# One core, nine slots: a 384-column text slot, expert bias products in pairs, a new order of rounds, and the last slot's memory step written out

## The chip, the cores and the metric

The kernel runs on one NeuronCore of one Trainium2 chip, all in float32. The metric is the device time of one execution in microseconds, as a median of several executions. Five engines work side by side: TensorE (PE, with weight loads shown as PEld), VectorE (DVE), ScalarE (ACT), GpSimd (POOL, which here only issues indirect DMAs) and SyncE (SP, which issues DMAs). Each runs its own instructions in order, and waits on semaphores for the others.

## The reference, cut to what matters

```python
h = tok(x)                         # 8 images x 1024 points: 8 sampled points each (4 corners, weighted),
                                   # attention of the point's query over its 8 samples, 8 heads
h = concat([h, txt(...)], axis=1)  # 8 x 77 text tokens: table lookups, projection, layer norm
h = h + attn(layernorm(h))         # the memory step, below
h = h + ffn(layernorm(h))          # 6 experts, top 2 per token, three layers each
def attn(x):
    keys, queries, values = x @ Wk, x @ Wq, x @ Wv
    alr = sigmoid(x @ Wlr + blr) * MAX_ALR
    # loss over ALL tokens: sum(mean((lmm(Ws, bs, keys) - values)**2, -1) * alr)
    gWs, gbs = grad(loss)(Ws, bs)
    nWs, nbs = adamw_step(Ws, gWs), adamw_step(bs, gbs)   # p*(1-LR*WD) - LR*g/(|g|+EPS)
    return lmm(nWs, nbs, queries)
def lmm(Ws, bs, x):                # two layers
    for i in range(2): x = x + silu(x @ Ws[i] + bs[i])
    return x
def ffn(f):
    p = softmax(relu(f @ rw1 + rb1) @ rw2 + rb2);  top_w, top_i = top_k(p, 2)
    e = relu(relu(f @ ew1 + eb1) @ ew2 + eb2) @ ew3 + eb3      # per expert
    return sum(softmax(top_w) * e[top_i])
```

The gradient is a sum over all tokens, so no token's second half of the memory step can begin before the last token's gradient is in.

## The kernel before, in words

Tokens live in nine slots of 128 partitions x 512 columns (`h_all`, `q_all`): slot 0 is text, slots 1 to 8 are the images. A slot holds 8 chunks of 64 features; two chunks stand on the two halves of the partitions after a transpose, so a slot has 4 pairs of 128 columns. Text fills 5 of the 8 chunks; the rest are zeros.

**Image loop** (`Fori` over 8 images, 8 chunks each, L733, L898, L1073, L1395). POOL issues 64 indirect gathers per image (L725), DVE weighs the corners (L1414), PE sums and transposes them (L913) and makes keys and values (L924, L925), DVE does the attention. In the gaps the memory step of the slot before is worked off. Image 8's own memory step has no next image to hide in.

**Last slot** (after the loop). DVE finishes the attention, adds the bias sums (L1241) and the gradients of the slot before (L1246), and normalises (L1458 to L1467). Then the same `mlp_stage` (PE), `mlp_part` (ACT) and `mlp_round` (DVE) as in the loop run one after the other: transpose of `u`; `z1`; its sigmoid; `s1`; `z2` as two products (L816 on `k0`, L817 on `s1`); its sigmoid; `s2`; the residual and the loss factor in `res` and `dp` (L1271 to L1278); `dk` = W2^T dz2; `dz1`; transposes; gradients (L850, L855). `keep_busy(n)` (L864) issues n products whose result nobody reads.

**Update** (`phase23_tensor` L346, `phase23_vector` L540). DVE masks the gradient (L547), one product stacks its four blocks (L351), one maps the first layer's through Wk (L354), and DVE makes the ratio g/(|g|+eps) over all 130 columns (L559 to L563), places four blocks of new weights (L567) and sets `updated`, for which PE and ACT wait.

**Phase 3** (`phase3_tensor`, `phase3_scalar`, `phase3_vector`). Per slot the operations of `c1`: `z1`, `z2` (new layers), `ce` (centring), `va` (variance; products of 2 columns, L382), `rb` (rstd turned onto the columns, L387), `rh`, `lg` (router), `r3` (turned routing weights, L403); their ACT and DVE counterparts (`g1`, `g2`, `s1`, `k1`, `h1`, `s2`, `h2`, `ns`, `u2`, `be`, `se`, `we`, ...). Three tables, `PE_ROUNDS`, `ACT_ROUNDS`, `DVE_ROUNDS`, fix by hand after which part of which round each of them is issued; entry -1 is the lead ahead of round 0. Slot s and expert pair p make unit t = 3s + p. Round t issues, in this order: part 0 of the table; for t-4 divisible by 3 the bias product `eb3` (L434: 12 rows x 512 columns); first half of `l3(t-4)` (L449) and of `l2(t-1)` (L427); `l1(t)` (L415); second halves; parts 1 and 2. `l1` uses the two halves of the array's rows at once, and an `l3` half and an `l2` half that stand next to each other do too. ACT applies the relus (L530, L536), DVE multiplies by the routing weights (L682) that SP has fetched from DRAM (L338) and adds the result to the slot (L690), SP stores it (L328).

```python
c1_part(t, 0)                                            # L460
if t >= 4 and (t - 4) % EPAIRS == 0: eb3((t - 4) // EPAIRS)
if t >= 4: l3(t - 4, 0)
if 1 <= t <= UNITS: l2(t - 1, 1)
if t < UNITS: l1(t)
```

## Time and profile before

| | us |
|---|---|
| median of 3 runs | 879.82 (879.6 to 883.92) |
| the profiled execution | 885.02 |
| its span | 883.2 |
| loop and last attention, to the normalised last slot | 0 to 691.8 |
| last slot's memory step and update | 691.8 to 717.4 |
| phase 3 | 717.4 to 883.2 |

### The profile page before, as it was taken

The page shows a single profiled execution, that of the slowest core. Times are in us where ns is not written, and L with a number is a line of the kernel's source. Part 1 is how long each engine was busy: PE and PEld are TensorE (multiplying, and loading weights), DVE is VectorE, ACT ScalarE, POOL GpSimd, SP SyncE. Part 2 cuts the span into 40 slices and gives each one's busy share as a digit, 9 for nine tenths or more (in the row PEclk, how much of TensorE's full clock was granted, in tenths as well). Part 3 has the DMA queues.
Part 4 walks back from the last instruction along what each step waited for, and adds up shares of the span by engine and source line. Part 5 has one row for each costly group of instructions (what it writes and reads, how often), then busy time and mean ns, then how long its engine had stood idle before and what let it go on. Part 6 is the DMA issues. An engine that isn't in the chain of part 4 may idle for free.

```text
span 883.2 us, 12782 instructions
## 1 busy us (share of the span) xinstructions
PE 667.4 (76%) x3889; PEld 471.0 (53%) x3889; DVE 693.6 (79%) x1709; ACT 321.8 (36%) x828; POOL 498.0 (56%) x526
## 2 busy tenths in 40 slices
PE   5477776676677668867866766677678988999997
PEld 4366575455555656754655556466547654333322
DVE  6697987797888879778978888797789668886644
ACT  1143224134322422342243224223323355765664
POOL 4777777777777777777777777777771000000000
PEclk9587979899899888879999998899899998999999
DMA  7343343334333433433343334333331000363656
GB/s 221 89 156 102 108 150 105 106 102 154 103 105 108 148 106 102 154 103 105 105 150 107 101 110 145 101 107 103 104 105 32 0 1 0 73 150 90 164 133 154
DMA packets 32479, 96.39 MB, mean 109 GB/s; under 512 B 9788, under 2 KB 9868, under 8 KB 31176
## 3 DMA queue, kind: packets, MB, share of 16 engines
q0 software_dynamic: 24896, 67.35, 25.5%
q1 hardware_dynamic: 7344, 28.54, 11.3%
q10 hardware_dynamic: 216, 0.22, 0.1%
q8 instruction: 12, 0.20, 0.1%
q14 instruction: 11, 0.09, 0.0%
HBM read 93.49 MB, written 2.58 MB: 109 GB/s over the span
## 4 chain that ended last, share of the span: by engine, by line
POOL 51%; PE 19%; issue 18%; DVE 8%; ACT 1%; DMA 1%; POOLq 1%; SPq 0%; ACTq 0%; DVEq 0%
POOL gath L725 51%; PE b_kv L415 3%; PE b_v L427 3%; PE b_aux L449 2%; PE b_w L449 1%; DVE gathw L1414 1%; PE b_smp L864 1%; PE b_aux L382 1%; DMA xref<-x_ref 1%; PE b_aux L434 1%; PE b_aux L797 1%; PE b_smp L427 1%; DVE ho L1311 1%; PE b_aux L403 1%; DVE xrefw L1175 0%
## 5 line engine op out<-in xcount | busy, mean ns | idle before, releaser
L725 POOL DMA_INDIRECT gath<-x_pairs,row x512 | 488.2, 953 | 163.3 <-issue 155.4
L1414 DVE TENSOR_TENSOR gathw<-gath,b_w 128x512 f32<-128x512 f32 x256 | 158.7, 682 | 99.0 <-DMA gath<-x_pairs,row 98.5
L913 PE MATMUL b_smp<-w_early,gathw 128*128 128x128 f32 x1024 | 165.6, 315 | 83.5 <-DVE gathw L1414 83.5
L913 PEld LDWEIGHTS b_smp<-w_early,gathw 128*128 128x128 f32 x1024 | 132.0, 160 | 129.4 <-DVE gathw L1414 121.9
L924 PE MATMUL b_kv<-w_late,smpT 128*128 128x128 f32 x512 | 117.4, 316 | 102.4 <-DVE h_all L1317 101.7
L924 PEld LDWEIGHTS b_kv<-w_late,smpT 128*128 128x128 f32 x512 | 90.0, 220 | 119.7 <-issue 103.6
L967 ACT ACTIVATE smpT<-b_smp 128x512 f32<-128x512 f32 x64 | 38.2, 598 | 182.8 <-PE b_smp L913 182.5
L1311 DVE TENSOR_REDUCE ho<-av 128x64 f32<-128x512 f32 x66 | 64.1, 971 | 0.0
L925 PE MATMUL b_v<-w_late,smpT 128*128 128x128 f32 x256 | 60.5, 326 | 0.0
L1101 ACT ACTIVATE prob<-score 128x64 f32<-128x64 f32 x64 | 16.4, 257 | 108.3 <-DVE score L1322 108.3
L925 PE MATMUL b_kv<-w_late,smpT 128*128 128x128 f32 x256 | 52.9, 291 | 0.0
L682 DVE TENSOR_TENSOR gath<-gath,gathw 128x512 f32<-128x512 f32 x54 | 34.9, 687 | 22.2 <-DMA gathw<-rout_out 11.2
L925 PEld LDWEIGHTS b_v<-w_late,smpT 128*128 128x128 f32 x256 | 49.4, 240 | 0.0
L1294 DVE TENSOR_TENSOR qk<-b_kv,qry 128x512 f32<-128x512 f32 x65 | 44.5, 684 | 1.2 <-PE b_v L925 1.2
L1306 DVE TENSOR_REDUCE score<-qk 128x64 f32<-128x512 f32 x65 | 43.9, 676 | 0.0
L925 PEld LDWEIGHTS b_kv<-w_late,smpT 128*128 128x128 f32 x256 | 42.1, 207 | 0.0
L797 PE MATMUL b_aux<-t_uT,w_late 128*128 128x512 f32 x72 | 35.4, 595 | 0.0
L536 ACT ACTIVATE gath<-b_kv,w_late 128x1024 f32<-128x1024 f32 x27 | 30.1, 1116 | 8.3 <-PE b_kv L415 8.3
L415 PE MATMUL b_kv<-q_all,w_late 64*128 64x512 f32 x108 | 31.4, 659 | 0.0
L449 PE MATMUL b_aux<-gath,w_late 64*64 64x512 f32 x108 | 29.7, 625 | 1.7 <-issue 0.8
L427 PE MATMUL b_v<-gath,w_late 64*64 64x512 f32 x108 | 29.6, 625 | 0.0
L427 PE MATMUL b_smp<-gath,w_late 64*64 64x512 f32 x108 | 29.1, 614 | 0.1
(362 smaller groups left out, 1225.5 us busy)
## 6 DMA issues: line engine op xcount, KB each, us to landing
gathw<-rout_out SPq DMA_DIRECT2D x54, 256.0 KB, 5.1
xref<-x_ref SPq DMA_DIRECT2D x9, 1024.0 KB, 5.7
gath<-x_pairs,row POOLq DMA_INDIRECT x512, 2.7
tokens_out<-h_all SPq DMA_DIRECT2D x9, 256.0 KB, 2.0
w_late<-late SPq DMA_DIRECT2D x1, 2089.5 KB, 12.0
w_early<-early SPq DMA_DIRECT2D x1, 424.0 KB, 3.4
rout_out<-xref ACTq DMA_DIRECT2D x9, 24.0 KB
txt_cat<-txt_table,txt_row POOLq DMA_INDIRECT x5, 6.1
```

Of the source, the lines that this page charges most:

```text
L415: last = pe.matmul(e1_bank[:, b * COLS:(b + 1) * COLS], par("ew1")[half[b], p * P:(p + 1) * P], q_of(s)[half[b], :], start=True, stop=True)
L427: last = pe.matmul(e2_bank[x][half[k], :], par("ew2")[half[x], p * C:(p + 1) * C], e1[half[x], t % 2, b * COLS:(b + 1) * COLS], start=True ...
L449: last = pe.matmul(dst[half[k], :], par("ew3")[half[x], p * P + k * C:p * P + (k + 1) * C], e2r[half[x], t % 2, x ^ k, :], start=(x == 1 a ...
L725: pool.indirect_dma_start(dst, None, table, bass.IndirectOffsetOnAxis(ap=index.bitcast(U32), axis=0), engine_sem=index_used).then_inc(done ...
L797: return pe.matmul(dst[:, :], w, src[:, :], start=True, stop=True)
L913: last = pe.matmul(b_smp[:, j * 128:(j + 1) * 128], gathw[:, c % 2, k, j * 128:(j + 1) * 128], ident, is_transpose=True, start=(k == 0), s ...
L924: pe.matmul(b_k[:, cols], smpT[:, c % 2, cols], par("wk2"), start=True, stop=True)
L925: last = pe.matmul(b_v[c % 2][:, cols], smpT[:, c % 2, cols], par("wv2"), start=True, stop=True)
L1294: dve.tensor_tensor(qk[:, :].rearrange("p (n c) -> p n c", n=POINTS), b_k[:, :].rearrange("p (n c) -> p n c", n=POINTS), qry[:, c * C:(c + ...
L1306: raw = step(dve.tensor_reduce(sc.rearrange("p n h -> p (n h)"), qk[:, :].rearrange("p (m d) -> p m d", d=DH), AX, ALU.add))
L1311: summed_values = step(dve.tensor_reduce(ho[:, :], av[:, :].rearrange("p (n c) -> p c n", n=POINTS), AX, ALU.add))
L1414: dve.tensor_tensor(gathw[:, c % 2, :, j * 128:(j + 1) * 128].rearrange("p k (n c) -> p n k c", n=2), gath[:, c % RING, two, :].rearrange( ...
```

## The change

Constants and tiles: `TXT_PAIRS = 3`; slot 0 has `width` 384 and three pairs everywhere in phase 3, its store and its shares too. `mkw2` = Wk W2 is made ahead of the loop (one more product of 128 columns on PE, one more copy on ACT). `stack` and `gmask` go; `stacks` (256 columns) comes. `eb3`'s weights stand twice, on partitions 0 and 32. The routing weights of odd slots land on partitions 32 to 43.

```diff
+        def width(slot):
+            return TXT_PAIRS * 128 if slot == 0 else COLS
+        def base_of(slot):
+            return 32 * (slot % 2)
+        def routT(slot):
+            at = base_of(slot)
+            flat = xref[at:at + ROUT, :, :, :, :].rearrange("p j k n c -> p (j k n c)")
+            return flat[:, (slot % GROUP) * COLS:(slot % GROUP) * COLS + width(slot)]
+        def last_slot_tensor(pe, keep_busy, transpose4, gradients):
...
+            mm(b_aux[2], par("mw1"), T["uT"]).then_inc(made("z1"), 1)
+            mm(z2, mkw2[:, :], T["uT"], stop=False)
+            mm(lr, par("mlr"), T["uT"]).then_inc(made("lr"), 1)
+            mm(v, mvk[:, :], T["uT"], stop=False)
+            pe.wait_ge(sem("s1_ready"), 1)
+            mm(z2, par("mw2"), T["s1"], start=False).then_inc(made("z2"), 1)
+            mm(v, ident, T["s1"], start=False, stop=False)
+            mm(k0, par("mk"), T["uT"]).then_inc(made("k0"), 1)
+            pe.wait_ge(sem("s2_ready"), 1)
+            mm(v, ident, T["s2"], start=False).then_inc(made("v"), 1)
+            keep_busy(4)
+            keep_busy(1)
+            pe.wait_ge(sem("dz2_done"), LAST_SLOT)
+            mm(z2, par("mw2t"), T["dz2"]).then_inc(made("dk"), 1)
+            transpose4(b_aux[2], T["dz2"]).then_inc(made("dz2t"), 1)
...
+            transpose4(b_v[1], T["dz1"]).then_inc(made("dz1t"), 1)
+            mm(v, par("mq"), T["uT"]).then_inc(made("q"), 1)
+            gradients(LAST_SLOT, AUX_B, lambda name: PRIME + SLOTS + 1, lambda name: LAST_SLOT)
+        def last_slot_vector(dve, step, sync, link):
...
+            dve.scalar_tensor_tensor(T["dp"][:, :], T["lr"][:, :], 1.0, b_v[0][:, :], ALU.add, ALU.mult
+                                     ).then_inc(read("v"), 1)
+            dve.scalar_tensor_tensor(T["dz2"][:, :], T["dp"][:, :], full, T["d2"][:, :], ALU.mult, ALU.mult
+                                     ).then_inc(sem("dz2_done"), 1)
+            step(dve.tensor_reduce(bias_sums[:, 1:2], T["dz2"][:, :], AX, ALU.add))
...
         def phase23_tensor(pe, keep_busy):
-            pe.wait_ge(sem("grad_masked"), 1)
-            pe.matmul(b_aux[0][:, 0:258], par("stack"), grad[:, :], start=True, stop=True).then_inc(made("gsum"), 1)
-            keep_busy(2)
+            pe.wait_ge(sem("grad_whole"), 1)
+            for b in range(2):
...
+                pe.matmul(b_aux[1][:, 0:128]..., par("stacks")[:, b * 128:(b + 1) * 128], layers, start=(b == 0), stop=(b == 1))
+            for b in range(2):
+                last = pe.matmul(b_aux[1][:, 128:130], par("stacks")[:, b * 128:(b + 1) * 128], grad[:, 256:258], ...)
+            last.then_inc(made("gsum"), 1)
+            keep_busy(1)
             pe.wait_ge(sem("ghat_done"), 1)
...
-            keep_busy(8)
+            pe.matmul(b_w[:, :], par("mq"), T["uT"][:, :], start=True, stop=False, skip_group_check=True)
+            for j in range(PAIRS):
...
+            last.then_inc(made("hq"), 1)
             pe.wait_ge(updated, 1)
...
                 elif name == "z2":
                     pe.wait_ge(k1_done, n)
+                    pe.wait_ge(updated_deep, 1)
...
-                if t >= 4 and (t - 4) % EPAIRS == 0:
-                    eb3((t - 4) // EPAIRS)
+                if t >= 4 and (t - 4) % (2 * EPAIRS) == EPAIRS - 1 and (t - 4) // EPAIRS < SLOTS - 1:
+                    eb3((t - 4) // EPAIRS, False)
+                    eb3((t - 4) // EPAIRS + 1, True)
+                if t == LAST + 4:
+                    eb3(SLOTS - 1, True)
...
+            def ratio(at, g):
+                link(dve.scalar_tensor_tensor(gpar[:, at], g, -1.0, g, ALU.mult, ALU.max))
+                link(dve.tensor_scalar(gpar[:, at], gpar[:, at], 1e-8, None, ALU.add))
+                link(dve.reciprocal(gpar[:, at], gpar[:, at]))
+            dve.wait_ge(made("gsum"), 1)
+            dve.tensor_copy(gtmp[0:C, 0:C], b_aux[1][0:C, C:2 * C]).then_inc(sem("ghat_done"), 1)
+            link(dve.tensor_copy(grad2[:, 0:130], b_aux[1][:, 0:130]))
+            ratio(bs, gb)
+            dve.wait_ge(made("gw1"), 1)
+            link(dve.tensor_copy(g1, b_aux[2][:, 0:C]))
+            ratio(w1, g1)
+            move(w1, g1)
+            place_blocks(0, w1, updated)
+            move(bs, gb)
+            dve.tensor_scalar(hnb[:, :], npar[:, bs], 0.5, None, ALU.mult).then_inc(updated_bias, 1)
+            ratio(w2, g2)
+            move(w2, g2)
+            place_blocks(1, w2, updated_deep)
...
             link(dve.tensor_scalar(stat[:, 1, :], stat[:, 0, :], -1.0 / C, None, ALU.mult))
-            add_grads(PRIME + IMAGES + 1)
             dve.tensor_tensor(chunked(T["u"][:, :]), chunked(h_all[:, SLOTS, :]), bc(stat[:, 1, :], C), ALU.add
                               ).then_inc(sem("mean_done"), 1)
+            add_bias_sums(PRIME + IMAGES)
+            add_grads(PRIME + IMAGES + 1)
```

`move` is the multiplication of the ratio by g and the step on the parameters, `place_blocks` two copies of 64x64. ACT waits for `updated_bias` where it waited for `updated`. The bias sums of the last slot move from ACT (L1035, L1036) to DVE.

The tables are new as a whole; one line of PE's, before and after, in the middle rounds:

```diff
-                     8: ([("lg", 5), ("ce", 6)], [("va", 6), ("ce", 7), ("ce", 8)], []),
-                     9: ([], [("va", 7), ("va", 8)], []),
+                     7: ([("ce", 7)], [("va", 7)], []),
+                     8: ([], [("ce", 8)], []),
```

What stands in PE's row is shown at four places. First the last slot, from `z1` to the product `dk`: before (`t_k` is `k0`),

```order
L797 MATMUL b_aux<-t_uT,w_late 128x512 x2
L864 MATMUL b_smp<-w_early 128x256 x3
L816 MATMUL b_aux<-t_k,w_late 128x512
L817 MATMUL b_aux<-t_s,w_late 128x512
L797 MATMUL b_aux<-t_uT,mvk 128x512
L797 MATMUL b_aux<-t_uT,w_late 128x512 x2
L822 MATMUL b_aux<-t_uT,w_late 128x512
L825 MATMUL b_aux<-w_early,h_all 128x128 x4
```

and after:

```order
L371 MATMUL b_aux<-t_uT,w_late 128x512
L371 MATMUL b_kv<-t_uT,mkw 128x512
L371 MATMUL b_v<-t_uT,w_late 128x512
L371 MATMUL b_kv<-t_uT,mvk 128x512
L371 MATMUL b_kv<-t_s,w_late 128x512
L371 MATMUL b_kv<-t_s,w_early 128x512
L371 MATMUL b_w<-t_uT,w_late 128x512
L371 MATMUL b_kv<-t_s,w_early 128x512
```

Behind `s1` (`t_s`) there stands one product ahead of `z2`'s sigmoid instead of two; the product on `k0` is replaced by one on `mkw2` and `uT` that stands ahead of the wait; the query products `q` and `hq` have left the chain.

Second, PE between the gradient sum and the first product of phase 3, before,

```order
L351 MATMUL b_aux<-grad,w_late 128x258
L864 MATMUL b_smp<-w_early 128x256 x2
L354 MATMUL b_aux<-gtmp,w_late 128x64
L864 MATMUL b_smp<-w_early 128x256 x8
L372 MATMUL b_aux<-q_all,nw 128x512 x2
```

and after:

```order
L482 MATMUL b_aux<-grad,w_late 128x128 x2
L485 MATMUL b_aux<-grad,w_late 128x2 x2
L1033 MATMUL b_smp<-w_early 128x256
L490 MATMUL b_aux<-gtmp,w_late 128x64
L493 MATMUL b_w<-t_uT,w_late 128x512
L496 MATMUL b_w<-w_early,h_all 128x128 x4
L516 MATMUL b_aux<-q_all,nw 128x384
```

The eight filler products are gone, and the last slot's `hq` stands in their place.

Third, PE in phase 3's first rounds. Before, around `r3` of slot 0 (L403, `rout` is its input; L415 is `l1`, L427 `l2`, L375 `z2`),

```order
L375 MATMUL b_aux<-q_all,nw 128x512
L403 MATMUL b_aux<-w_early,rout 12x128 x4
L427 MATMUL b_smp<-gath,w_late 64x512 x2
L415 MATMUL b_kv<-q_all,w_late 128x512 x2
L427 MATMUL b_v<-gath,w_late 64x512 x2
```

and after, the same place (L549 is `r3`, L561 `l1`, L573 `l2`, L520 `z2`):

```order
L573 MATMUL b_v<-gath,w_late 64x384 x2
L549 MATMUL b_aux<-w_early,rout_pad 12x128 x3
L520 MATMUL b_aux<-q_all,nw 128x512
L542 MATMUL b_aux<-w_late,rhT 128x24 x2
L573 MATMUL b_smp<-gath,w_late 64x384 x2
L561 MATMUL b_kv<-q_all,w_late 128x384 x2
```

`r3` of slot 0 stands ahead of a `z2` where it stood behind one, and everything of slot 0 is narrower.

Fourth, PE at the first bias products. Before, in round 4 (L434 is `eb3`, L449 `l3`),

```order
L387 MATMUL b_aux<-w_early,xrefw 128x128 x4
L434 MATMUL b_aux<-xref,w_late 128x512
L449 MATMUL b_aux<-gath,w_late 64x512 x2
L427 MATMUL b_smp<-gath,w_late 64x512 x2
L415 MATMUL b_kv<-q_all,w_late 128x512 x2
```

and after, in round 6 (L582 is `eb3`, L602 `l3`):

```order
L542 MATMUL b_aux<-w_late,rhT 128x24 x2
L582 MATMUL b_aux<-xref,w_late 128x384
L582 MATMUL b_w<-xref,w_late 128x512
L602 MATMUL b_aux<-gath,w_late 64x384 x2
L573 MATMUL b_smp<-gath,w_late 64x512 x2
```

The bias products of slots 0 and 1 stand next to each other, on two banks, behind `l3` products of slot 0 instead of ahead of them.

## Rows read from the trace of the kernel before

**Rows 1.** Page: POOL's busy tenths in 40 equal slices of the span.

```profile
POOL 4777777777777777777777777777771000000000
```

**Rows 2.** Stretches: length; PE, PEld, DVE, ACT, POOL busy (count); clock; DMA.

```profile
718.00:750.00 32.00, 28.42 (x95) 13.31 (x93) 26.30 (x59) 21.45 (x37) 0.00 (x0) 0.89 0.00 0
750.00:790.00 40.00, 39.87 (x213) 14.89 (x212) 34.24 (x104) 28.44 (x45) 0.00 (x0) 1.00 0.38 95
790.00:830.00 40.00, 40.00 (x242) 14.60 (x242) 24.16 (x66) 25.28 (x39) 0.00 (x0) 0.96 0.51 126
830.00:884.00 54.00, 47.16 (x282) 12.45 (x280) 28.54 (x59) 29.86 (x41) 0.00 (x0) 0.98 0.59 149
```

**Rows 3.** Waits of POOL over the span: total us, times, longest.

```profile
POOL gath L725 <- issue: 155.4, 510, 0.3
...
POOL gath L725 <- DVE gathw L1414: 0.3, 1, 0.3
```

**Rows 4.** Timeline of DVE, last slot and update: start, us, engine, line, op, form.

```profile
686.12 0.42 DVE L1246 TENSOR_TENSOR grad<-grad,b_aux 128x256 f32<-128x256 f32 x1
...
687.84 0.69 DVE L1464 TENSOR_REDUCE var<-t_sq 128x8 f32<-128x512 f32 x1 [0.70 <-ACT t_sq L1119]
...
704.22 0.69 DVE L1278 TENSOR_TENSOR t_dz<-t_dp,t_d 128x512 f32<-128x512 f32 x1
706.70 0.69 DVE L1281 TENSOR_TENSOR t_dp<-t_dp,b_aux 128x512 f32<-128x512 f32 x1 [1.78 <-PE b_aux L797]
...
710.85 0.42 DVE L1246 TENSOR_TENSOR grad<-grad,b_aux 128x256 f32<-128x256 f32 x1
...
714.67 0.97 DVE L561 RECIPROCAL gtmp<-gtmp 128x130 f32<-128x130 f32 x1
...
719.96 0.69 DVE L581 SCALAR_TENSOR_TENSOR t_u<-t_sg,t_k 128x512 f32<-128x512 f32 x1 [2.58 <-ACT t_k L488]
```

**Rows 5.** Timeline of PE, last slot and update.

```profile
691.91 0.63 PE L756 MATMUL b_aux<-w_early,t_u 128*128 128x128 f32 x4 [1.93 <-DVE t_u L1467]
...
697.66 1.02 PE L817 MATMUL b_aux<-t_s,w_late 128*128 128x512 f32 x2
...
703.91 1.89 PE L864 MATMUL b_smp<-w_early 128*128 128x256 f32 x8
705.64 1.02 PE L797 MATMUL b_aux<-t_dz,w_late 128*128 128x512 f32 x2
...
711.85 0.70 PE L351 MATMUL b_aux<-grad,w_late 128*128 128x258 f32 x2 [1.12 <-DVEq L549]
...
713.71 3.72 PE L864 MATMUL b_smp<-w_early 128*128 128x256 f32 x16
717.44 1.98 PE L372 MATMUL b_aux<-q_all,nw 128*128 128x512 f32 x4
```

**Rows 6.** Timeline of PE, first, middle and late rounds of phase 3.

```profile
753.73 1.13 PE L415 MATMUL b_kv<-q_all,w_late 64*128 64x512 f32 x4
...
760.27 0.60 PE L403 MATMUL b_aux<-w_early,rout 128*12 128x128 f32 x4
...
840.91 1.12 PE L434 MATMUL b_w<-xref,w_late 12*128 12x512 f32 x2
841.96 0.65 PE L449 MATMUL b_w<-gath,w_late 64*64 64x512 f32 x2
...
842.98 1.13 PE L415 MATMUL b_kv<-q_all,w_late 64*128 64x512 f32 x4
...
858.74 1.13 PE L415 MATMUL b_kv<-q_all,w_late 64*128 64x512 f32 x4
...
862.23 1.13 PE L415 MATMUL b_kv<-q_all,w_late 64*128 64x512 f32 x4
```

**Rows 7.** Stretches of PE alone in phase 3: length, busy (count), clock, DMA.

```profile
732.00:735.00 3.00, 3.00 (x11) 0.57 0.00 0
...
802.00:805.00 3.00, 3.00 (x13) 0.65 0.23 87
```

More of the change, by code:

```diff
@@ L355, in phase23_tensor @@
                       ).then_inc(made("gw1"), 1)
-            keep_busy(8)
+            pe.wait_ge(read("k0"), LAST_SLOT)
+            pe.matmul(b_w[:, :], par("mq"), T["uT"][:, :], start=True, stop=False, skip_group_check=True)
+            for j in range(PAIRS):
+                cols = slice(j * 128, (j + 1) * 128)
+                last = pe.matmul(b_w[:, cols], h_all[:, SLOTS, cols], ident, start=False, stop=(j == PAIRS - 1),
+                                 skip_group_check=True)
+            last.then_inc(made("hq"), 1)
@@ L442, in l3 @@
                     after(pe, l3_made, min(t, LAST))
+                    if opens(s) and p == 0:
+                        after(pe, y_done, s - 1)
                 elif t < LAST:
@@ L1119, in _ @@
             act.activation(T["sq"][:, :], T["u"][:, :], ACT.Square).then_inc(sem("var_done"), 1)
-            for part in ("u", "sg1", "k0", "sg2", "lr", "q", "hq", "k1t", "dz2t", "dz1t", "bias_sums"):
-                mlp_part(part, last_now, h_all[:, SLOTS, :], q_all[:, IMAGES, :], h_all[:, IMAGES, :])
+            last_slot_scalar(act, copy)
             phase3_scalar(act, copy)
```

366 lines of the change are left out of this document (234 added, 132 removed), and 18 rows, old and new, of the table DVE_ROUNDS.

## The prediction

> **What bounds the kernel now.** First the row of the page that shows POOL's busy share by slice: it is the same from the second slice to the thirtieth, and then nothing [rows 1]. Second POOL's waits: 510 gathers with 0.3 us of issue between them, 155.4 us in all, and only 0.3 us of waiting for DVE [rows 3]. So from the first gather to about 657 us the loop runs at the rate at which POOL issues, and what the other engines do in it or ahead of it is hidden. After it nothing is: the rest of the 883.2 us is a chain through DVE, ACT and PE for the last slot and the update, and then phase 3. Third the table of stretches: from 750 to 830 us PE is busy 79.9 of 80 us, from 718 to 750 us 28.4 of 32 with DVE at 26.3, and in the last 54 us PE 47.2 [rows 2]. Phase 3 is PE's, except that its first 35 us are shared with a DVE that is nearly full, and its late rounds are bound by a loop of waits. Fourth the timelines, from which the terms come.
>
> **Ahead of the loop and in it: 0.** The added product, the added copy on ACT and the added clearing on DVE stand behind the instruction that lets POOL start, and POOL never waits for what they delay [rows 3]. If that cover went, they would cost some 0.5 us (an estimate: three operations, each at most half of the 0.42 of [rows 4]). The late weights are 128 columns fewer; nothing waits for them.
>
> **A. Normalising the last slot: -0.5 us.** The addition of the gradients (0.42 us, at 686.12) and the tiny one of the bias sums go behind the centring; DVE idles 0.70 us there for ACT's squares, and takes them in [rows 4]. Bounds -0.6 and -0.3.
>
> **B. Memory step, to the moment the gradients are added: -1.8 us.** I follow the chain from the transpose at 691.91 [rows 5] and put the durations of the same operations in their new order.
> - `s1` stays where it is (about 696.7, since the product that waited for it stands 0.9 ahead of 697.66). Ahead of `z2`'s sigmoid there is one product instead of two: the second of before ended at 698.7 (697.66 + 1.02) [rows 5]; the new one ends at 697.8, since three other products are in front and just done. -0.9.
> - Sigmoid (two ACT operations, 0.7 each as the one for which DVE idles 0.70 [rows 4]) to 699.2, `s2` 0.74 to 700.0, its derivative 1.4 to 701.4, the product `ident s2` and `dp`, 0.7, to 702.1, `dz2` 0.7 to 702.85. Before, `dz2` ended at 704.9 [rows 4]: -2.1, because `res` and the loss factor are no longer three DVE operations of 0.6.
> - `dk` waited for filler: eight passes from 703.91 were running, it began at 705.64 [rows 5]. Now five fillers (0.46 us each by 3.72/16 for a pass [rows 5], two passes a product) end at about 703.1, so `dk` starts there: -2.6. `dz1` ends at 705.4, before 708.1 (706.70 + two operations of 0.7) [rows 4].
> - Some is given back: the query product `q` (0.9 us) now stands between the transposes and the gradients, and eight transposes for `k1t` stand behind `dk`. Gradients begin at 706.9 and end at 708.9; DVE adds them at 709.0 instead of 710.85 [rows 4]. Net -1.85; the bias sums on DVE (two of 0.6) lie in waits.
> Bounds: -0.9 if DVE's copy of `dz1t` or the sums come late by their own length, -2.7 if `q` hides.
>
> **C. Update, to the first product that DVE makes of phase 3: -1.5 us.** Before: 710.85 to `s1` of slot 0 at 719.96, 9.1 us [rows 4]. Now: the mask (0.4) goes; the stacking is four products instead of one, 1.1 us against 0.7 [rows 5]; the ratio is made on 64 columns for the first layer, its reciprocal about 0.54 instead of 0.97 [rows 4]; only two of four blocks are placed before `updated`. My sum puts the first phase 3 product at 714.2 (before 717.44 [rows 5]), -3.25. But DVE has then the biases (0.6) and the second layer (2.0) to do before it takes up slot 0, so `s1` starts at 716.6, which is -3.35 in all with B, -3.8 with A. PE and ACT are up to 0.5 us further ahead than that, and wait. Bounds for A to C together: -2.5 and -5.
>
> **D. Slot 0 in 384 columns: -2.9 us if PE is the bound.** A product of 512 columns takes about 0.9 us (two `z1` in 1.98) [rows 5], and an `l1` 1.06 from start to next start [rows 6]; a quarter is 0.21. In the lead: `z1`, `z2`, `ce` 0.21 each, and of `va` and `rb` two and one of their short passes (`r3`'s four take 0.60 [rows 6]), 0.4: -1.0. In the rounds: three `l1` and six `l2` halves that no `l3` accompanies, nine of 0.21: -1.9. The `l3` halves of slot 0 run beside full-width `l2` halves of slot 1 and give nothing. DVE has some 12 operations of slot 0, 0.13 us less each. Lower bound 0, where DVE sets the pace.
>
> **E. Bias products in pairs: -3.8 us.** One costs 1.05 us (840.91 to 841.96) and nothing runs beside it [rows 6]. Nine become four pairs and one. No row shows two products of 12 rows side by side. The nearest is `l1`, whose two products on 64 rows each take 1.06 us together (842.98 row and the next start) [rows 6]; so a pair costs between 1.05 and 2.1, and I take 1.05: 4 x 1.05 = 4.2 saved. In late rounds without other work there is slack: such a round takes 3.49 us (858.74 to 862.23) [rows 6] where its three steps are 3 x 1.05 = 3.15, so one of the removed ones was partly free: -3.8.
> The Trainium skill (TensorEngine Tiling, Key Properties) says that different row tiles load and multiply in parallel, and (Restrictions and Gotchas) that they may not write the same PSUM bank at once; the pair writes two banks. No row here shows 32-row tiles in a pair; by the page the pair would be as I took it.
>
> **F. New order of rounds: 0, between -4 and +4.** What it could win: PE idles 3.6 us from 718 to 750 (32 - 28.4) [rows 2], and the granted clock falls there and at 802 us: 0.57 of 3 us, 0.65 of 3 us, about 1.2 us lost in each [rows 7]; there are three such places in phase 3. PE had just worked on the 2-column products of `va` before two of them. The new table takes two back-to-back `va` apart. What it could lose: the router of slot 0 is asked for earlier. Before, `r3` of slot 0 ran at 760.27, 6.5 us behind `l1(0)` at 753.73 [rows 6]. Now `r3` stands ahead of a `z2`, some 4.2 us behind `l1(0)`, while DVE still owes the choice of experts: behind `u2(2)`, which lets the lead end, stand two wide operations and about thirty small ones, by my estimate 7 us. That is a wait of about 1.8 us, and DVE, full there [rows 2], can't catch up. I set gain and loss equal.
>
> **Sum.** A to C -3.8, D -2.9, E -3.8, F 0: -10.5. The profiled execution took 885.02 (span 883.2), so it would take 874.5. It stands 5.2 above the median of 879.82, which belongs to other executions of the same kernel; I take the same difference from it: 869.3 us.
>
> **Rivals.**
> 1. *The pairs don't overlap* (the change doesn't do what it says). For it: no row shows it. Against: `l1` overlaps [rows 6]. Each pair costs 2.1, E is 0: 869.3 + 3.8 = 873.1. Chance 0.1.
> 2. *DVE becomes the bound of the first 50 us of phase 3.* For it: 26.3 of 32 and 34.2 of 40 us busy [rows 2], operations of the router moved forward. Against: PE was never idle from 750 to 830. Then D's lead part and the first rounds' are lost and the wait for `r3` stands: -10.5 + 2.9 + 1.8 = -5.8, 874.0. Chance 0.17.
> 3. *The order wins*: idle and slow clock of the first 35 us mostly go, 3.6 + 2.4 less what DVE keeps: -10.5 - 4 = 865.3. Chance 0.18.
> 4. *Slower: the clock falls before phase 3.* The place is the update: eight fillers, 3.7 us of PE work up to the first product [rows 5], are replaced by 1.3 us of work and a wait, and `z2` of slot 0 waits for the second layer. If PE runs the lead at 1.2 GHz, its 28.4 busy us double; less the idle 3.6 and the 3 us already lost to the clock, +21: 890. It decides from about 15 us of full-clock work done at half rate, since -10.5 must be eaten and 4.4 more. Against: before, PE idled 1.93 and 1.12 us right there [rows 5] with the clock not below 0.89 in the stretch that follows [rows 2].
> The Trainium skill (TensorE: Matmul & The Clock Gate, Part 4) says that transposes don't count as busy for the clock; the new last slot has 16 of them close together and fewer fillers. By that rule the time would be rival 4's 890, by the rows it stays 869.3; the rows show no stretch of this kind. Chance 0.04.
>
> My forecast has the remaining 0.51.
>
> **Numbers.** Predicted 869.3. The range is to hold 8 of 10: from 864.5 (rival 3 with 0.8 more) to 875.5 (rival 2 with the low bound of A to C); rival 4 and tails of both sides are outside. About 0.5% or 4.4 us is what a measurement here can tell from no change, so faster means under 875.4: forecast, rivals 1 and 3 whole, most of rival 2: 0.89. Same 0.07, slower 0.04.
>
> **What would show it.** A: DVE's gradient addition of 0.42 us behind the centring, idle before the variance under 0.2 us. B: `dk` about 2.6 us earlier after the transpose of `u`. C: 3.3 us less from that transpose to the first phase 3 product; `s1` of slot 0 about 2.4 us behind it. D: `l1` of 384 columns at 0.85. E: both products of a pair within 1.1 us, their starts nearly equal. F: `l1(0)` 5 to 8 us earlier than 753.73, an idle stretch of PE before `r3` of slot 0, and how many 3 us stretches have a clock under 0.9. The forecast is wrong if phase 3 from its first product to the end is shortened by under 4 us, or if the loop ends other than at 657 us.

## The result, and the profile after

| | before | changed |
|---|---|---|
| median, first comparison (4 runs each) | 881.48 (879.60 to 883.92) | 869.74 (868.65 to 871.31) |
| median, second comparison on another chip (11 and 6 runs) | 883.21 (879.87 to 886.55) | 871.57 (867.83 to 873.17) |
| profiled executions | 885.02 | 868.65 and 873.17 |
| span: to the transpose of `u` / update / phase 3 | 691.9 / 25.5 / 165.8 | 689.1 / 22.2 / 155.4; second 689.2 / 22.2 / 159.8 |

Ratios 0.984 (0.9805 to 0.9876) and 0.9861 (0.9835 to 0.9886): 11.7 and 11.6 us faster, where the prediction had a difference of 10.5 and a time of 869.3. The two profiled executions of the changed kernel are the same program and differ by 4.3 us in phase 3. So the rows by stage come first. Windows of the changed kernel's first profile (length; PE, PEld, DVE, ACT, POOL busy; clock; DMA): the lead of phase 3 up to `l1(0)`, then the rounds up to `l1(26)`, then four stretches of 3 us.

```profile
711.28:744.37 33.09, 29.79 (x111) 14.57 (x111) 30.27 (x80) 24.19 (x44) 0.00 (x0) 0.95 0.00 0
744.37:853.38 109.01, 107.24 (x661) 36.00 (x660) 76.53 (x206) 75.46 (x113) 0.00 (x0) 1.00 0.53 135
...
732.00:735.00 3.00, 3.00 (x5) 1.01 (x4) 2.76 (x10) 0.60 (x1) 0.00 (x0) 0.50 0.00 0
735.00:738.00 3.00, 2.99 (x20) 1.81 (x19) 2.56 (x7) 2.19 (x5) 0.00 (x0) 0.99 0.01 3
...
774.00:777.00 3.00, 3.00 (x14) 0.88 (x12) 1.96 (x4) 2.27 (x4) 0.00 (x0) 1.00 0.94 235
777.00:780.00 3.00, 3.00 (x21) 0.72 (x20) 2.28 (x5) 2.49 (x5) 0.00 (x0) 1.00 0.96 235
```

The same stretches of the same kernel's second profile:

```profile
711.44:745.72 34.28, 30.99 (x112) 15.69 (x112) 30.50 (x81) 24.31 (x44) 0.00 (x0) 0.90 0.00 0
745.72:857.90 112.18, 110.42 (x661) 36.63 (x659) 76.55 (x205) 75.48 (x113) 0.00 (x0) 0.97 0.52 131
...
732.00:735.00 3.00, 3.00 (x7) 1.19 (x5) 2.73 (x11) 0.71 (x2) 0.00 (x0) 0.56 0.00 0
735.00:738.00 3.00, 3.00 (x13) 2.43 (x12) 1.94 (x5) 1.64 (x3) 0.00 (x0) 0.50 0.01 3
...
774.00:777.00 3.00, 3.00 (x12) 0.56 (x8) 1.73 (x3) 0.88 (x2) 0.00 (x0) 0.50 0.97 221
777.00:780.00 3.00, 3.00 (x11) 0.74 (x10) 1.54 (x3) 1.43 (x2) 0.00 (x0) 0.50 0.97 214
```

The clock stands at 0.5 (1.2 GHz) from 774 to 780 us in one execution and at 1.00 in the other. Before, the lead and the rounds read:

```profile
717.44:753.73 36.29, 32.71 (x112) 15.62 (x113) 29.82 (x68) 24.61 (x44) 0.00 (x0) 0.91 0.00 1
753.73:869.86 116.13, 114.72 (x663) 37.59 (x662) 77.40 (x209) 76.67 (x112) 0.00 (x0) 0.99 0.54 133
```

Now the chain of the last slot, answering to [rows 4]: DVE of the changed kernel, from the end of attention to the squares' reader. The gradient addition (L1412) stands behind the centring (L1626), and the wait for ACT is 0.30 us where it was 0.70 (the prediction had under 0.2).

```profile
682.52 0.22 DVE L1483 TENSOR_TENSOR h_all<-ho,ha 128x64 f32<-128x64 f32 x1
...
683.70 0.69 DVE L1626 TENSOR_TENSOR t_u<-h_all,stat 128x512 f32<-128x512 f32 x1
684.31 0.15 DVE L1407 TENSOR_TENSOR grad<-grad,bias_sums 128x2 f32<-128x2 f32 x1
684.38 0.41 DVE L1412 TENSOR_TENSOR grad<-grad,b_aux 128x256 f32<-128x256 f32 x1
685.09 0.69 DVE L1631 TENSOR_REDUCE var<-t_sq 128x8 f32<-128x512 f32 x1 [0.30 <-ACT t_sq L1286]
```

Before, the same operation that ends attention was at

```profile
684.86 0.22 DVE L1317 TENSOR_TENSOR h_all<-ho,ha 128x64 f32<-128x64 f32 x1
```

so from it to the transpose of `u` it took 7.05 us (691.91, [rows 5]) and takes 6.54 (689.06 - 682.52). PE of the changed kernel from that transpose to phase 3, answering to [rows 5]:

```profile
689.06 0.66 PE L925 MATMUL b_aux<-w_early,t_u 128*128 128x128 f32 x4 [1.60 <-DVE t_u L1634]
...
693.94 1.02 PE L371 MATMUL b_kv<-t_s,w_late 128*128 128x512 f32 x2
...
697.18 1.13 PE L371 MATMUL b_kv<-t_s,w_early 128*128 128x512 f32 x2 [0.51 <-DVE t_s L445]
698.14 2.32 PE L1033 MATMUL b_smp<-w_early 128*128 128x256 f32 x10
700.30 1.02 PE L371 MATMUL b_kv<-t_dz,w_late 128*128 128x512 f32 x2
...
706.64 0.71 PE L482 MATMUL b_aux<-grad,w_late 128*128 128x128 f32 x4 [0.52 <-DVE grad L473]
...
709.49 1.05 PE L496 MATMUL b_w<-w_early,h_all 128*128 128x128 f32 x8
711.28 1.74 PE L516 MATMUL b_aux<-q_all,nw 128*128 128x384 f32 x4 [0.73 <-ACT h_all L1134]
```

`dk` (700.30) is 11.24 us behind the transpose where it was 13.73, the first phase 3 product 22.22 where it was 25.53. And DVE at the end of the update: the second block of layer 2, then at once `s1` of slot 0, 2.31 us behind that product.

```profile
713.36 0.19 DVE L718 COPY nw<-npar 64x64 f32<-64x64 f32 x1
713.59 0.56 DVE L746 SCALAR_TENSOR_TENSOR t_u<-t_sg,t_k 128x384 f32<-128x384 f32 x1
```

Last, PE at `r3` of slot 0 (answer to [rows 6]), without the idle time that I had forecast, and at the second pair of bias products (L582), whose first passes start 0.01 us apart (each product has two) and are over when `l3` starts at 798.79, 1.06 us later.

```profile
744.37 0.92 PE L561 MATMUL b_kv<-q_all,w_late 64*128 64x384 f32 x4
745.22 1.05 PE L527 MATMUL b_aux<-w_late,t_sq 128*128 128x2 f32 x8
...
748.72 0.49 PE L549 MATMUL b_aux<-w_early,rout_pad 128*12 128x128 f32 x3
...
797.73 0.69 PE L582 MATMUL b_aux<-xref,w_late 12*128 12x512 f32 x1
797.74 0.69 PE L582 MATMUL b_w<-xref,w_late 12*128 12x512 f32 x1
798.26 0.59 PE L582 MATMUL b_aux<-xref,w_late 12*128 12x512 f32 x1
798.27 0.59 PE L582 MATMUL b_w<-xref,w_late 12*128 12x512 f32 x1
798.79 0.65 PE L602 MATMUL b_aux<-gath,w_late 64*64 64x512 f32 x2
```

### The profile page after: what moved, and what is told of

Same layout as the page of the kernel before. It is cut to its first block, busy times and chain, and to the rows that moved or that the text cites. A ratio compares the mean times of both kernels' runs of the same rounds, so it can differ in the third digit from the quotient of the medians.

```text
span 866.7 us, 12755 instructions
## 1 busy us (share of the span) xinstructions
PE 653.9 (75%) x3871; PEld 465.7 (54%) x3871; DVE 692.1 (80%) x1717; ACT 318.1 (37%) x824; POOL 496.6 (57%) x526
## 4 chain that ended last, share of the span: by engine, by line
POOL 54%; issue 19%; PE 17%; DVE 7%; DMA 1%; POOLq 1%; ACT 0%; SPq 0%; DVEq 0%
POOL gath L894 54%; PE b_kv L561 3%; PE b_v L573 3%; PE b_aux L602 2%; PE b_w L602 1%; PE b_smp L573 1%; DMA xref<-x_ref 1%; PE b_kv L371 1%; PE b_aux L582 1%; PE b_aux L527 1%; PE b_aux L549 1%; DVE gathw L1581 1%; PE b_aux L537 0%; PE b_aux L520 0%; DVE ho L1477 0%
## 5 line engine op out<-in xcount | busy, mean ns | idle before, releaser
L851 DVE TENSOR_TENSOR gath<-gath,gathw 128x512 f32<-128x512 f32 (+1 forms) x54 | 34.5, 671 | 21.3 <-PE b_w L602 8.6
L696 ACT ACTIVATE gath<-b_kv,w_late 128x1024 f32<-128x1024 f32 (+1 forms) x27 | 29.4, 1090 | 7.8 <-PE b_kv L561 7.8
L966 PE MATMUL b_aux<-t_uT,w_late 128*128 128x512 f32 x64 | 32.0, 603 | 0.0
L561 PE MATMUL b_kv<-q_all,w_late 64*128 64x512 f32 (+1 forms) x108 | 29.8, 629 | 0.0
L602 PE MATMUL b_aux<-gath,w_late 64*64 64x512 f32 (+1 forms) x108 | 27.8, 590 | 1.1 <-issue 0.6
L573 PE MATMUL b_smp<-gath,w_late 64*64 64x512 f32 (+1 forms) x108 | 28.4, 601 | 0.0
L573 PE MATMUL b_v<-gath,w_late 64*64 64x512 f32 (+1 forms) x108 | 28.4, 602 | 0.0
```

The costliest lines, as they stand in the source:

```text
L561: last = pe.matmul(e1_bank[:, b * COLS:b * COLS + width(s)], par("ew1")[half[b], p * P:(p + 1) * P], q_of(s)[half[b], :], start=True, stop ...
L573: last = pe.matmul(e2_bank[x][half[k], 0:width(s)], par("ew2")[half[x], p * C:(p + 1) * C], e1[half[x], t % 2, b * COLS:b * COLS + width(s ...
L602: last = pe.matmul(dst[half[k], 0:width(s)], par("ew3")[half[x], p * P + k * C:p * P + (k + 1) * C], e2r[half[x], t % 2, x ^ k, 0:width(s) ...
```

## The experiments

Medians of the kernel before on the three chips were 884.71, 886.84 and 883.21, so times are compared by their ratio to it; the changed kernel's is about 0.985. One hundredth of the ratio is 8.8 us, the intervals are some 2.6 us to either side, and differences between two experiments are uncertain by some 3.5: of those below between versions of the changed kernel, only bias_single's and combined's are larger. The profile is finer. The time from one start of `l1` to the next (a round) is the same to 0.03 us between executions of the same rounds, wherever the clock is full, but for a few late rounds that differ by 0.1 to 0.2. "Lost" below is that from the 3 us stretches of phase 3: (1 - clock) x 3, summed over those under 0.92. "At full clock" means that a slow stretch is taken out by comparing with the same instructions of an execution that had none there.

**The changed kernel again.** No edit.

> The changed kernel once more, unaltered, so that it has a time on the same chip as the experiments beside it, and a second profile. From the four first profiles that have its rounds 5 and 6 (a row of lg, r3, va, lg, rh, r3, lg and the bias products, 4.3 us of narrow products ahead of the pair) three show the clock falling there, at 771 to 777 us, and the first profile of the changed kernel does not. Theory (whether the clock falls at such a place is left to the single execution; the first profile was a lucky one): 0.984 to 0.987 of before, and this profile differs from the first by one or more slow stretches, with all durations at full clock alike. Rival (the changed kernel as a whole never falls there): the same single slow stretch near 732 us, phase 3 again 155.4 us.

871.57, ratio 0.9861. The rounds between the `l1` starts agree within 0.02 us except two: 8.42 against 9.50 us, and 4.99 against 7.10. These are the ones with the slow clock at 774 to 780. Phase 3 took 159.8 us with 7.3 lost, the first time 155.4 with 1.5 lost. The theory holds: the first profile was a lucky execution (868.65, the lowest of its four). The kernel before also had slow stretches in its profile, 5.4 us lost. Its twin without any up to 880 us is va_apart below, which has another order in two rounds only: phase 3 in 161.6 us, lead 33.74, rounds 114.50. The changed kernel without slow stretches would be at 155.0: a lead of 32.63 (lead_filled and combined), the first profile's rounds of 109.01, and 13.3 for the rest. Clock taken out, phase 3 is 6.6 us shorter, 1.1 in the lead and 5.5 in the rounds.

**The old order of rounds, in both kernels.** The three tables swapped; two lines of PE's as an example, old ones put into the changed kernel:

```diff
-                     7: ([("ce", 7)], [("va", 7)], []),
-                     8: ([], [("ce", 8)], []),
+                     8: ([("lg", 5), ("ce", 6)], [("va", 6), ("ce", 7), ("ce", 8)], []),
+                     9: ([], [("va", 7), ("va", 8)], []),
```

> The changed kernel with the three old tables of rounds, so F alone is undone. Theory 1, as predicted (the order is worth 0, and what phase 3 gained beyond D and E is chance): 869.7, within 1 us. Theory 2 (the order gave the 3.6 us by which phase 3 got shorter beyond the terms D and E, two thirds of it as two stretches of slow clock fewer): 873.3 us; the profile shows three stretches of 3 us in phase 3 with a granted clock under 0.9, where the changed kernel has one, and l1(0) about 36 us behind the first phase 3 product instead of 33.1. Rival (the old order loses more once slot 0 is narrow, as r3(0) and the bias pair then wait): 875 or more, with an idle stretch of PE ahead of the first pair.

874.62, ratio 0.988 (0.9849 to 0.9911): some 2.7 us slower than the changed kernel, less than the times can tell: the interval holds both theories (869.7 and 873.3 of 881.5 are 0.987 and 0.991). PE has no idle time ahead of the first pair, so the rival's wait is not there. Its profile:

```profile
711.45:747.30 35.85, 31.87 (x110) 15.83 (x110) 30.57 (x76) 23.90 (x44) 0.00 (x0) 0.90 0.00 1
747.30:859.25 111.95, 108.74 (x662) 36.68 (x661) 76.32 (x210) 75.02 (x112) 0.00 (x0) 0.98 0.53 133
```

5.1 us lost. In the rounds 1.7 of the 2.9 us over the changed kernel is clock, 1.2 is the order at full clock. How much of the lead's 2.8 is the order and how much the clock (3.4 lost against 1.5) isn't shown.

> The kernel before with the three new tables and nothing else, so F alone is done. Theory 1, as predicted (F is 0): 881.5, within 1 us. Theory 2 (the order gives the 3.6 us that D and E leave over, 2.4 of it as two stretches of slow clock that go): 877.9, with at most one stretch of 3 us under a clock of 0.9 in phase 3 and none near 802 us. Rival (the new order needs the narrow slot 0 and the paired bias products; alone it makes r3(0) or the first bias product wait): 881.5 or more, with an idle stretch of PE ahead of r3(0).

889.59, ratio 1.0032 (1.0009 to 1.0055): slower than the kernel before by 2.8 us. Its rounds take 119.2 us against 116.1 with as much lost to the clock (1.7 in both), so 3 us at full clock; no idle time ahead of `r3(0)`. The rival's sign was right and its wait was not there. But PE stands idle elsewhere, ahead of `l3` (L447) in rounds 6 and 12, where no bias product of this kernel stands and where the changed kernel has its first two pairs:

```profile
786.37 0.65 PE L447 MATMUL b_aux<-gath,w_late 64*64 64x512 f32 x2 [0.94 <-issue]
816.75 0.65 PE L447 MATMUL b_aux<-gath,w_late 64*64 64x512 f32 x2 [0.99 <-issue]
```

With the wide slot and single products the new order is slower at the same clock; with the narrow slot and the pairs its rounds are faster.

**Slot 0 at 512 columns.**

```diff
-            return TXT_PAIRS * 128 if slot == 0 else COLS
+            return COLS
-            return TXT_PAIRS if slot == 0 else PAIRS
+            return PAIRS
```

> The changed kernel with slot 0 at 512 columns and four pairs, so D alone is undone. Theory 1, as predicted (PE is the bound, 1.0 us in the lead and 1.9 in the rounds): 872.6 us, l1 of slot 0 at 1.06 us instead of 0.85. Rival (DVE sets the pace of the lead, and only the rounds' part counts): 871.6. Rival (narrow products of slot 0 lie in slack of the first rounds): 869.7 to 870.5.

874.73, ratio 0.9887 (0.9859 to 0.9915): 3.3 us slower, where 2.9 was predicted. By the profile the parts are larger:

```profile
712.25:748.10 35.85, 30.78 (x114) 15.03 (x115) 31.44 (x81) 24.95 (x44) 0.00 (x0) 0.95 0.00 0
748.10:859.66 111.56, 109.58 (x662) 36.27 (x660) 77.59 (x205) 76.99 (x113) 0.00 (x0) 1.00 0.55 135
```

The rounds are 2.55 longer at full clock (0.64, 0.85, 0.64 and 0.21 in the first four, 0.16 in the sixth). The lead is 2.76 longer, but not all of that is the width. Up to the product on `h_all` of slot 3 both leads had a full clock:

```profile
731.54 1.92 PE L523 MATMUL b_v<-h_all,w_late 128*128 128x512 f32 x2 [0.17 <-DVE h_all L753]
```

in the changed kernel, 20.26 us behind the first phase 3 product (711.28), and

```profile
734.23 1.10 PE L523 MATMUL b_v<-h_all,w_late 128*128 128x512 f32 x2 [0.17 <-DVE h_all L753]
```

here, 21.98 behind it (712.25): 1.72 longer. Against leads at full clock it is still 1.71 longer at 738.80. What follows is the clock, which fell here at 739 to 745 us and cost 1.5 us, and in the changed kernel at 732 to 735 us, where it cost 0.5. So D in the lead is worth 1.7 us, and 4.3 in all.

**Only DVE's operations of slot 0 wide.**

```diff
-                th, zb, si = (t[s % SETS][:, 0:width(s)] for t in (TH, ZB, SI))
+                th, zb, si = (t[s % SETS][:, :] for t in (TH, ZB, SI))
+                h_of, q_of = (lambda s: h_all[:, s, :]), (lambda s: q_all[:, s, :])
...
```

> The changed kernel with five of DVE's operations on slot 0 in the lead (s1, k1, h1, s2, h2) at 512 columns instead of 384; nobody reads the added columns, and PE's and ACT's work stays narrow. Undoing D as a whole made the lead 2.8 us longer (35.85 against 33.09, each with 1.5 to 1.7 us lost to a slow clock), where I had predicted 1.0 by PE's count alone. Theory (DVE sets the pace of the lead, and its 12 narrower operations of slot 0 are what I left out of D): five operations of 0.13 us put 0.65 us back into the lead. Rival (PE sets it): 0.

871.55, the same as the changed kernel's 871.57. The lead had a full clock here and took 33.31 us; the two other leads of a narrow slot 0 at full clock (lead_filled and combined below) took 32.63. The difference is 0.68, as the theory had it. PE's waits show the mechanism. The changed kernel's timeline of PE at the first `z2` and the first `ce` of the lead:

```profile
715.26 0.91 PE L520 MATMUL b_kv<-q_all,nw 128*128 128x384 f32 x2 [0.52 <-DVE q_all L748]
...
719.35 0.88 PE L523 MATMUL b_aux<-h_all,w_late 128*128 128x384 f32 x2 [0.79 <-DVE h_all L753]
```

The same two products in this kernel:

```profile
715.85 0.91 PE L520 MATMUL b_kv<-q_all,nw 128*128 128x384 f32 x2 [0.92 <-DVE q_all L749]
...
720.21 0.88 PE L523 MATMUL b_aux<-h_all,w_late 128*128 128x384 f32 x2 [1.06 <-DVE h_all L754]
```

PE waits 0.40 and 0.27 us longer there, and the 0.68 is complete at the second product. These lines stand ahead of any slow stretch and of any filler, so the comparison is free of both. Five operations of DVE carry over to PE in full: 0.68 of the 1.7 us. The other 1.0 is the size of the prediction's count of PE's columns, but no run widens PE's products alone.

**Bias products one by one, and pairs on the same rows.**

```diff
-                return s % 2 == 0 and s < SLOTS - 1
+                return False
...
-                if t >= 4 and (t - 4) % (2 * EPAIRS) == EPAIRS - 1 and (t - 4) // EPAIRS < SLOTS - 1:
-                    eb3((t - 4) // EPAIRS, False)
-                    eb3((t - 4) // EPAIRS + 1, True)
-                if t == LAST + 4:
-                    eb3(SLOTS - 1, True)
+                if t >= 4 and (t - 4) % EPAIRS == 0:
+                    eb3((t - 4) // EPAIRS, True)
```

> The changed kernel with the nine bias products issued one by one at their old places (rounds 4, 7, 10, ...), so E's pairing alone is undone; the odd slots' still stand on rows 32 to 43. Theory 1, as predicted: each of the four products that had a partner costs its 1.05 us again, less the slack of one late round: 869.7 + 3.8 = 873.5. Rival (the pairs save all of 4.2, since a late round has no slack): 873.9. Rival (another place of the bias products matters as much as the partner; a lone one next to two va brings the slow clock back): 875 or more, with a stretch of 3 us under a clock of 0.7 near 800 us.

879.19, ratio 0.9939 (0.9912 to 0.9966): 7.9 us slower, more than theory 1 or the first rival had for E; it is the second rival's "875 or more". Its profile lost 6.8 us to the clock, 1.7 in the lead and 5.1 in the rounds, at 771 to 780 and 795 to 800. Round by round at full clock the six single products in busy rounds cost 0.84 and five times 1.05 (one of them stood in a slow round and is taken at 1.05), two in late rounds 0.56 and 0.67: 7.3. The last two pairs, removed, give back 0.52 and 0.67. The first two give back next to nothing, because PE then waits in their place, ahead of the same `l3`:

```profile
773.43 0.91 PE L602 MATMUL b_aux<-gath,w_late 64*64 64x384 f32 x2 [0.81 <-issue]
806.94 0.65 PE L602 MATMUL b_aux<-gath,w_late 64*64 64x512 f32 x2 [0.99 <-issue]
```

From the `l1` before it to this `l3` it takes 7.22 and 4.16 us, with the pairs 7.40 and 4.16. DVE's multiplication by the routing weights, which this `l3` reads, ends 0.1 us ahead of it both times (773.33 and 806.83). The profile names no releaser, but nothing else that this `l3` needs ends so close, so I take it that PE waits for DVE. Sum: 7.3 - 1.4 = 5.9 us at full clock, where the prediction had 3.8. The rounds of this profile are 10.75 longer than the changed kernel's; the other 4.8 is what the slow stretches cost. So E is two things here: the overlap of the partners, and pairs that stand where PE would be idle. The second rival was right that the place matters as much as the partner. Whether the single products make the clock fall more often (5.1 us lost in the rounds, against none and 3.4 in the changed kernel), one profile does not tell.

```diff
-            return 32 * (slot % 2)
+            return 0
```

> The changed kernel with both slots' routing weights on partitions 0 to 11, so the two products of a pair stand next to each other but on the same rows of the array. Theory 1 (it is the second row tile that lets them overlap): a pair takes 2.1 us instead of 1.06, four of them 4.2, the time 873.5 to 873.9. Rival (two products of 12 rows on two banks overlap wherever they stand, or the pair's cost is not in the path): 869.7.

874.21, ratio 0.9888 (0.9861 to 0.9916), 3.4 us slower. The same pair as above now runs one after the other:

```profile
800.83 1.12 PE L582 MATMUL b_aux<-xref,w_late 12*128 12x512 f32 x2
801.79 0.59 PE L582 MATMUL b_w<-xref,w_late 12*128 12x512 f32 x1
```

(The window ends at 802 us and shows one pass of the second.) The rounds with a pair at full clock are 0.74, 0.86 and 0.85 us longer, and all rounds together 4.6, 1.5 of it lost to the clock. So it is the second row tile that lets the two overlap; it is worth some 3.2 us here and not the theory's 4.2, and the rest of E's 5.9, by difference, is the place.

**Only the last slot's part.** The edits of the kernels old_order, full_text and bias_single together; what stays of the change is, at its core,

```diff
+            last_slot_tensor(pe, keep_busy, transpose4, gradients)
+            last_slot_scalar(act, copy)
+            last_slot_vector(dve, step, sync, link)
```

> The changed kernel with D, E and F undone together (slot 0 at 512 columns, single bias products, old tables): what is left of the change is the last slot's memory step and the update. Theory 1, as predicted for A to C: 3.8 us under the kernel before, 881.5 - 3.8 = 877.7 (bounds 876.5 to 879). In its profile 22.2 us from the transpose of u to the first phase 3 product, as in the changed kernel, against 25.5 before; phase 3 from there as long as before, 165.8 us. Rival (the loop too became 2.3 us shorter by the change, since in the changed kernel u was transposed at 689.06 instead of 691.91, of which A explains 0.5): 875.4, with the transpose again at about 689. Rival (the loop's 2.3 us is the spread of single executions): the transpose anywhere from 688.5 to 692.

Ratio 0.9958 (0.9926 to 0.999), 3.7 us faster than before, with an interval of 0.9 to 6.5; predicted 3.8 for A to C. From the transpose of `u` (689.84) to the first phase 3 product (712.07) 22.23 us, as in the changed kernel. The transpose at 689.84 fits the spread that the second rival names, and does not rule out the first. Phase 3 took 167.8 with 6.6 lost, against 165.8 with 5.4.

**The update undivided.**

```diff
...
-            ratio(w1, g1)
-            move(w1, g1)
+            ratio(whole, g)
+            move(whole, g)
             place_blocks(0, w1, updated)
-            move(bs, gb)
+            place_blocks(1, w2, updated_deep)
             dve.tensor_scalar(hnb[:, :], npar[:, bs], 0.5, None, ALU.mult).then_inc(updated_bias, 1)
-            ratio(w2, g2)
-            move(w2, g2)
-            place_blocks(1, w2, updated_deep)
```

> The changed kernel with the update made over all 130 columns at once, as before (one ratio with a reciprocal of 0.97 us instead of three of 0.17, 0.55 and 0.55), layer 1's blocks placed first. Sum from rows of the two profiles: the first phase 3 product 0.5 to 0.7 us later than 22.2 behind the transpose of u, s1 of slot 0 about 2.4 behind that product, since DVE is through with its part 0.7 us sooner after it. Theory 1 (the start of the lead passes on to l1(0) one for one): the time grows by 0.6. Theory 2 (DVE, 30.3 of 33.1 us busy in the lead, sets its pace, and DVE's total work in the update is smaller undivided): 0 or up to 0.3 less.

871.18, ratio 0.9878 (0.9847 to 0.9908). The first phase 3 product came 22.66 us behind the transpose, +0.44; `l1(0)` 55.31 behind it, as in the changed kernel's first profile. That looks like theory 2, but both leads have a slow stretch, at different places. At `lg` of slot 0, ahead of both stretches (730.47 here, 730.78 in the changed kernel), 0.28 of the 0.44 is left: 42.00 us behind the transpose against 41.72. So DVE makes up 0.16 in the lead, and neither theory is borne out; the time does not tell them apart.

**Two tests of the clock.** The first on the kernel before:

```diff
-                     9: ([], [("va", 7), ("va", 8)], []),
-                     10: ([], [], [("r3", 3)]),
+                     9: ([], [("va", 7)], []),
+                     10: ([("va", 8)], [], [("r3", 3)]),
...
```

> The kernel before with one edit: va(8) goes from round 9, right behind va(7), into round 10, with its reader ev(8). Near 802 us of the profile before, two va (2-column products) and a bias product of 12 rows, 2.9 us in all, stood ahead of a stretch of 3 us with a clock of 0.65. Theory (it is this row of narrow products that makes the clock fall): the clock near 802 us stays at 1.0, and the time is 1.2 us shorter, 880.3. Rival (the place alone doesn't decide; va(8) and the bias product are still next to each other, 2.0 us): the slow stretch stays, 881.5.

887.15, ratio 0.9991 (0.9967 to 1.0016): no effect. Its profile has no slow stretch in phase 3 before 880 us, also not in the lead, where the kernel before fell at 732 [rows 7] and not one instruction was changed. So the stretch at 802 proves nothing here, and one profile cannot judge such an edit.

> The changed kernel with two products that nobody reads in the lead, 256 columns ahead of rb(0) and 384 ahead of lg(0), where PE idled 0.36 and 0.66 us. Behind that place stood the only slow stretch of phase 3 (clock 0.50 from 732 to 735 us). Theory (idle and narrow products ahead of it make the clock fall): the stretch stays at 1.0 and the time is 1.3 us shorter, 868.4. Rival (it falls for another reason or a little later): 869.7 to 870.1, the fillers lie in idle time or cost up to 0.3.

```diff
+        FILL = {("rb", 0): 256, ("lg", 0): 384}
+                if op in FILL:
+                    pe.matmul(b_w[:, 0:FILL[op]], ident, w_early[:, 0:FILL[op]], start=True, stop=True)
...
```

872.97, ratio 0.9835 (0.9799 to 0.9871) against 0.984 and 0.9861: no difference that this can tell. The slow stretch of the lead was gone, and another of 3.4 us was at 771 to 780. But dve_wide_text had none in the lead either, without fillers: not shown to be their doing.

**A version meant to be faster.**

```diff
-            keep_busy(4)
-            keep_busy(1)
+            keep_busy(4)
...
-                     5: ([], [("lg", 3)], [("r3", 1), ("va", 6), ("lg", 4), ("rh", 5), ("r3", 2), ("lg", 5)]),
-                     6: ([], [("z2", 8)], []),
+                     5: ([], [("lg", 3)], [("r3", 1), ("va", 6), ("lg", 4), ("z2", 8), ("rh", 5), ("r3", 2), ("lg", 5)]),
...
```

> A version meant to beat the changed kernel, of three edits: four fillers instead of five ahead of dk (dz2 was done 0.4 us before dk began); the two fillers of lead_filled; and z2(8) moved from behind the bias pair into the row of narrow products of round 5, between lg(4) and rh(5), with its reader g2(8) and with k1(8) ahead of it. Sum: transpose of u to the first phase 3 product 21.8 instead of 22.2; the slow stretch near 732 us and the one at 771 to 777 us both gone, 1.3 and up to 3 us where they occurred: 1 to 3 us under changed_again, phase 3 at 153.5 to 155. Rival (the clock falls somewhere else, or DVE reaches lg(4)'s reader 0.7 us later because of k1(8), and PE waits for it): no gain over changed_again, with an idle stretch of PE in round 5.

875.51, ratio 0.9911 (0.9889 to 0.9933), 3.9 us slower than the changed kernel beside it. The filler part did its bit: 21.99 us instead of 22.24 to the first product, and the lead behind it took 32.63 as in lead_filled, so an earlier start does pass on to `l1(0)`. The moved `z2(8)` cost more, and by another wait than I had named. Waits of PE from 766 to 776 us:

```profile
PE b_aux L548 <- ACT t_dz L647: 1.7, 1, 1.7
PE b_aux L519 <- DVE cvar L758: 0.5, 1, 0.5
```

`r3(2)` (L548) shares its bank with `z2(8)` and waits until ACT has read it. The round took 12.35 us instead of 8.42, and the clock fell behind it all the same (1.7 lost). No version here beats the changed kernel.

## Why the prediction was right, and where it was not

- **A: right.** -0.5 predicted, 7.05 - 6.54 = 0.51 measured.
- **B: right, -1.8 against 1.83.** The gradients are added 17.11 us behind the transpose of `u` (706.17) where it was 18.94. `dk` came 2.5 earlier (2.6 predicted), held by the fillers as forecast.
- **C: right.** Transpose to first phase 3 product 3.31 less (3.3), `s1` of slot 0 2.31 behind it (2.4). A to C alone: 3.7 by the time (interval 0.9 to 6.5), 3.8 predicted.
- **D: the time right (3.3 for 2.9), the parts too small.** At full clock it is 4.3. "-1.0 in the lead" is by PE's columns; the lead gave 1.7. What was left out is DVE's part, "some 12 of slot 0, 0.13 us less each", which I had named and not counted: five of them are worth 0.68. The rounds gave 2.55 in the new order and 1.84 in the old one, where 1.9 was predicted.
- **E: the mechanism right, the size not.** A pair costs 1.06 where 1.05 was taken, and on the same rows it is two again; rival 1 fell with that. By the Trainium skill (TensorEngine Tiling, Key Properties: different row tiles in parallel) this was to be expected, and the trace agrees. But the sum charged each of the four pairs at 1.05 and let only one late round have slack. In the new order two pairs lie in waits of PE, and E is worth 5.9 at full clock instead of 3.8. In the old order the pair of round 6 costs its full 1.05, and PE waits 0.84 us for DVE where the product of round 4 is gone; E is worth some 2.5 there.
- **F: 0 was between two answers, and it can't be priced by itself.** The feared 1.8 us wait ahead of `r3(0)` wasn't there: PE had no idle time before 748.72. `l1(0)` came 9.4 and 8.0 us earlier than 753.73, where I had 5 to 8. My 7 us for DVE's work ahead of it were too many; which part of them was not looked into. Alone, the order costs 2.8 us by the time and 3 at full clock in the rounds, plus by difference 0.6 in the lead (33.74 in va_apart, and 32.63 + 1.7 for a wide slot in the new order). In the changed kernel its rounds win 1.2. The 2.7 by the time there is within the uncertainty. Rival 3 seemed to come in the first profile (10.3 us off phase 3 where D and E were to give 6.7); the repeat shows 6.0, and at full clock it is 6.6.
- **Rival 2** was half right: DVE is a bound of the lead. But that is what made D pay more, since slot 0 is narrow for DVE too. **Rival 4** did not come: in the changed kernel the granted clock was 1.00 from 689 to 729 us. The Trainium skill (TensorE: Matmul & The Clock Gate, Part 4) has it that transposes don't count as busy; here that rule did not decide, since behind the transposes of the last slot the clock stayed full.
- **The loop: a misreading.** I wrote that it ends at about 657 us. The last gather starts at 666.59 us before and at 665.38 in the changed kernel, and POOL's row has a 1 in the thirty-first slice [rows 1]. By the letter of my own last sign ("or if the loop ends other than at 657 us") the forecast would be wrong; no term hung on it. From its end to the end of attention there were 1.1 us less in the first profile of the changed kernel than before; in its own repeat this time was 1.1 longer again, so that is the spread of executions. Whether the loop itself became shorter stays open: a gather took 948 to 956 ns on average in eleven profiles with the new last slot and 953, 954 and 960 in the three with the old one; on the one chip that ran both, 950 and 956 against 954 and 960. At 512 gathers 3 ns is 1.5 us.

The sum of 10.5 is close to the measured 11.7, and at full clock closer still: 3.8 ahead of phase 3 and 6.6 in it are 10.4. For A to C that is understanding. For phase 3 it is in good part luck: D's 4.3 and E's 5.9 to 6.0 are together 3.5 us more than predicted, and the order, set at 0, takes 3.6 away when it is put into the kernel before. The three terms are not independent, and the sum treated them as if they were.

## What to carry to other kernels

Before explaining a difference of a few us between two profiles, profile one of the kernels twice and compare stage by stage: what doesn't repeat is not the change. Where two engines share a stage, count the edit on both. A product that is taken out saves nothing where its engine then waits for another: look for what comes next in each round before you multiply one price by a count. An order made for new widths is worth testing on the old ones: here the sign of its rounds changes.
